# Rotated queries and keys in two float32r parts instead of three bf16 parts, with the order of every engine laid out anew

**Trace summary.** One profiled execution on the slowest core, in us unless ns is written; L12 is line 12 of the kernel. 1 busy time (PEld: TensorE's weight loads), 2 busy tenths in 40 slices (PEclk: granted clock), 3 DMA queues, 4 the chain that ended last, 5 costly groups with the idle time before them and its releaser, 6 DMA issues.

```text
span 177.0 us, 3711 instructions
## 1 busy us (share of the span) xinstructions
PE 150.0 (85%) x1136; PEld 101.7 (57%) x1136; DVE 128.0 (72%) x328; ACT 75.7 (43%) x172; POOL 63.0 (36%) x111
## 2 busy tenths in 40 slices
PE   6529776266979999999999999999999989995870
PEld 2329633115634876565888646674676965973850
DVE  1596899996797797958888874576647664847663
ACT  3331311571643577734266646771455033620310
POOL 6022414991570175400376111658001332006003
PEclk9975999955899999999999999999999999999698
DMA  4913468545513685425547740147740560100101
GB/s 117 302 38 89 141 198 290 151 135 116 146 27 80 201 241 137 127 73 129 161 105 220 224 139 0 32 146 206 220 118 2 168 192 29 34 0 0 59 2 59
DMA packets 21907, 21.47 MB, mean 121 GB/s; under 512 B 3008, under 2 KB 16128, under 8 KB 21888
## 3 DMA queue, kind: packets, MB, share of 16 engines
q1 hardware_dynamic: 21888, 21.24, 42.0%
HBM read 16.22 MB, written 1.05 MB: 98 GB/s over the span
## 4 chain that ended last, share of the span: by engine, by line
PE 40%; issue 25%; POOL 8%; DVE 7%; DMA 5%; SPq 3%; ACT 1%; POOLq 0%; DVEq 0%
PE shared L398 6%; PE sc_ps L571 5%; DMA w_dn<-in_w_dn 5%; PE shared L582 5%; POOL rstd L1123 5%; PE max_ps L543 4%; PE shared L645 3%; DVE mx L997 3%; PE shared L606 2%; POOL veps L1118 2%; SPq L424 2%; PE shared L637 2%; PE shared L676 2%; PE shared L591 1%; PE max_ps L539 1%
## 5 line engine op out<-in xcount | busy, mean ns | idle before, releaser
L997 DVE TENSOR_REDUCE mx<-max_ps 128x2 f32<-128x512 f32 (+1 forms) x48 | 31.1, 683 | 6.3 <-PE max_ps L543 6.3
L720 ACT ACTIVATE probs<-sc_ps 128x512 f32<-128x512 f32 x48 | 26.9, 597 | 14.1 <-PE sc_ps L571 13.9
L1151 POOL TENSOR_SCALAR_AFFINE_SELECT probs<-probs 128x512 f32<-128x512 f32 x32 | 20.5, 652 | 24.1 <-ACT probs L720 23.8
L398 PE MATMUL shared<-w_ex,xg 128*32 128x256 f32 x352 | 22.7, 381 | 0.0
L1118 POOL TENSOR_SCALAR veps<-mv 128x1 f32<-128x1 f32 x24 | 5.9, 244 | 43.7 <-DVE mv L849 43.7
L571 PE MATMUL sc_ps<-q_st,k_st 97*128 97x512 bf16 x48 | 17.2, 416 | 4.2 <-DMA q_st<-neg_mx 3.7
L1140 POOL TENSOR_TENSOR qk_parts<-qk_rest,qk_parts 128x256 bf16<-128x256 f32 (+1 forms) x12 | 8.0, 668 | 32.4 <-ACT qk_parts L741 32.4
L543 PE MATMUL max_ps<-k_st,q_st 96*128 96x128 bf16 (+1 forms) x128 | 18.5, 250 | 0.0
L398 PEld LDWEIGHTS shared<-w_ex,xg 128*32 128x32 f32 x352 | 11.3, 110 | 9.2 <-issue 1.7
L1123 POOL TENSOR_TENSOR rstd<-veps,half_power 128x1 f32<-128x1 f32 x24 | 13.5, 562 | 2.0
L543 PEld LDWEIGHTS max_ps<-k_st,q_st 96*128 96x128 bf16 x128 | 11.5, 100 | 4.0 <-issue 0.8
(11 more groups left out here) (118 smaller groups left out, 322.8 us busy)
## 6 DMA issues: line engine op xcount, KB each, us to landing
w_ex<-in_w_ex SPq DMA_DIRECT2D x44, 256.0 KB, 3.0
q_st<-qk_parts SPq DMA_DIRECT2D x48, 64.0 KB, 2.6
xt<-in_x_t SPq DMA_DIRECT2D x4, 256.0 KB, 3.5
x_bo<-in_x SPq DMA_DIRECT2D x1, 1024.0 KB, 5.9
out<-late SPq DMA_DIRECT2D x8, 128.0 KB, 1.7
k_st<-qk_parts SPq DMA_DIRECT2D x24, 32.0 KB, 2.3
tabs<-in_tabs SPq DMA_DIRECT2D x1, 385.5 KB, 4.8
w_qk<-in_w_qk SPq DMA_DIRECT2D x3, 128.0 KB, 4.3
```

What stands on the lines that cost most here:

```text
L398: last = pe.matmul(ps[TS * t:TS * (t + 1), n * D:(n + 1) * D], lhs[:, k, TS * j:TS * (j + 1)], w_ex[:, (NTILE * b + j) % RING, k, :], star ...
L720: act.activation(probs[:, i, :], sc_ps[n % 2][:, :], ACT.Exp, scale=SCALE)\
L997: dve.tensor_reduce(mx[:, c, int(u > 0), h:h + nh], max_ps[n % 2][:, :].rearrange("p (h k) -> p h k", h=nh), AX.X, ALU.max).then_inc(s["ma ...
L1151: pool.affine_select(out=block_p, in_=block_p, compare_op=ALU.is_ge, fill=0.0, base=0, pattern=[[0, R], [1, P]], channel_multiplier=-1)\
```

**Starting point.**

| what | value |
|---|---|
| time, median of 3 runs | 179.46 us (179.28 to 180.46) |
| the profiled execution: own time, and span of its trace | 178.75 us, 177.0 us |
| TensorE (PE) busy | 150.0 us, 85% of the span |
| VectorE (DVE) busy | 128.0 us, 72% |
| ScalarE (ACT) busy | 75.7 us, 43% |
| GpSimd (POOL) busy | 63.0 us, 36% |
| TensorE by fortieths of the span, in tenths | 6529776266979999999999999999999989995870 |
| `rest` on VectorE, L921 | 12 times, median 0.41 us |
| `mid` on ScalarE, L741 | 12 times, mean 0.42 us |
| `low` on GpSimd, L1140 | 12 times, mean 0.67 us |
| transfers of parts, L424 | 48 to `q_st`, 24 to `k_st` |

**Task.**

```python
q = (x @ Wq + bq).reshape(b, t, 16, 16)
k = (x @ Wk + bk).reshape(b, t, 4, 16)
v = (x @ Wv + bv).reshape(b, t, 4, 16)
q, k = _rope(q, k, t)
scores = einsum('bhtd,bhTd->bhtT', qh, kh) / sqrt(16)      # each key head serves 4 query heads
attn_w = softmax(scores + causal_bias, axis=-1)
attn = attn_w @ v;  x = layernorm(x + attn @ Wo + bo)
x = layernorm(x + expert_of_its_token(x))                  # silu(x W.T) * (x W.T), then W.T, with W = ctx_2048[e]
x = layernorm(x + relu(x @ W_up.T) @ W_down.T + sum(softmax(top2(x @ W_gate.T))) * (x @ W_expert))
```

**Change tried.** Rotated q and k are split into two float32r parts: ScalarE makes `high` (rounded to float32r) and one subtraction makes `low`, on VectorE for batch 0 and on GpSimd for the others. Steps `rest` and `mid` are gone. Three pairs of parts are stacked instead of six, on 48 partitions; key heads 0 and 1 with their query heads lie on partitions 0 to 47, key heads 2 and 3 on 64 to 111. The maximum's row is now float32 and moved in two transfers per batch (one for each half), and the row of ones in `k_st` is filled by two transfers rather than by a memset. The score matmuls read 48 (or 49) partitions of float32r instead of 96 (97) of bf16; their columns stay as they were. ORDER is new for all five engines.

```diff
-QPARTS = (0, 0, 0, 1, 1, 2)
-KPARTS = (0, 1, 2, 0, 1, 0)
+QPARTS = (0, 0, 1)
+KPARTS = (0, 1, 0)
+HALF = 64
+GH = G // 2
...
-        qk_parts = sb("qk_parts", [P, 2, 3, 3, S], BF16)
-        q_st = sb("q_st", [KQ + 1, 2, H, S], BF16)
-        k_st = sb("k_st", [KQ + 1, 3, G, S], BF16)
+        qk_parts = sb("qk_parts", [P, 2, 3, 2, S], F32R)
+        q_st = sb("q_st", [P, 2, HB, S], F32R)
+        k_st = sb("k_st", [P, 3, GH, S], F32R)
...
-        neg_mx = sb("neg_mx", [H, 2, S], BF16)
+        neg_mx = sb("neg_mx", [H, 2, S])
...
+        def low(eng, b, i):
...
+            eng.tensor_tensor(qk_parts[rows, b % 2, i, 1, :], qk_rot[rows, i, :],
+                              qk_parts[rows, b % 2, i, 0, :].bitcast(F32), ALU.subtract)\
+               .then_inc(s[lo_parts(b, i)[0]], 1)
...
+            def move(b, i, part):
+                for half in ((0, 1), (0,), (1,))[i]:
+                    for n in range(NPART):
+                        if (QPARTS if i else KPARTS)[n] == part:
+                            rows = slice(HALF * half + n * HD, HALF * half + (n + 1) * HD)
...
+                            sp.dma_start(dst.bitcast(F32), src.bitcast(F32)).then_inc(moved[i][b % 2], 16)
...
-                        last = pe.matmul(out[:, m, :], q_st[0:KQ, c, R * g + h, q0:q0 + P],
-                                         k_st[0:KQ, b % 3, g, 0:nk], start=False, stop=(h == hs[-1]),
+                        rows = slice(HALF * (g // GH), HALF * (g // GH) + KQ)
+                        last = pe.matmul(out[:, m, :], q_st[rows, c, R * (g % GH) + h, q0:q0 + P],
+                                         k_st[rows, b % 3, g % GH, 0:nk], start=False, stop=(h == hs[-1]),
...
-                    pe.matmul(sc_ps[n % 2][:, :], k_st[:, b % 3, g, k * P:(k + 1) * P],
-                              q_st[:, c, R * g:R * (g + 1), t * P:(t + 1) * P],
+                    rows = slice(HALF * (g // GH), HALF * (g // GH) + KQ + 1)
+                    pe.matmul(sc_ps[n % 2][:, :], k_st[rows, b % 3, g % GH, k * P:(k + 1) * P],
+                              q_st[rows, c, R * (g % GH):R * (g % GH + 1), t * P:(t + 1) * P],
```

```diff
 "sync", before:
-        ("move", 0, 0), ("move", 0, 1), ("move_high", 0, 2), ("move_mid", 0, 2), ("move", 0, 2),
-        ("load_late", 0, 1), ("move_mid", 1, 0), ("move_high", 1, 0), ("move_max", 0, 0), ("move", 1, 0),
 "sync", after:
+        ("move_high", 0, 0), ("move_high", 0, 1), ("move_low", 0, 0), ("move_low", 0, 1), ("move_low", 0, 2),
...
+        ("move_low", 1, 0), ("move_low", 1, 1), ("move_high", 1, 2), ("move_low", 1, 2), ("ones", 0, 0),
+        ("move_max", 0, 0), ("load_late", 0, 1), ("fetch_ex", 0, 0), ("move_high", 2, 0), ("move_max", 1, 0),
```

More of the change, by code:

```diff
@@ L66 @@
 TPG = P // TS
+NGRP = -(-SLOTS // P)
 GROUPS = ((0, 1), (2,))
@@ L84 @@
[L84 to L88, removed]
@@ new lines @@
+        ("fetch_ex", 0, 1), ("fetch_ex", 0, 2), ("move_high", 2, 1), ("move_high", 2, 2), ("move_low", 2, 0),
+        ("move_low", 2, 1), ("fetch_ex", 0, 3), ("move_low", 2, 2), ("fetch_ex", 0, 4), ("fetch_ex", 0, 5),
+        ("fetch_ex", 0, 6), ("fetch_ex", 0, 7), ("fetch_ex", 0, 8), ("move_high", 3, 0), ("move_low", 3, 0),
+        ("move_low", 3, 1), ("fetch_ex", 0, 9), ("fetch_ex", 0, 10), ("fetch_ex", 1, 0), ("move_high", 3, 1),
+        ("move_low", 3, 2), ("fetch_ex", 1, 1), ("move_high", 3, 2), ("fetch_ex", 1, 2), ("fetch_ex", 1, 3),
@@ new lines @@
+        ("fetch_ex", 1, 4), ("move_max", 2, 0), ("fetch_ex", 1, 5), ("fetch_ex", 1, 6), ("fetch_ex", 1, 7),
+        ("fetch_ex", 1, 8), ("fetch_ex", 1, 9), ("fetch_ex", 1, 10), ("fetch_ex", 2, 0), ("fetch_ex", 2, 1),
+        ("fetch_ex", 2, 2), ("fetch_ex", 2, 3), ("fetch_ex", 2, 4), ("move_max", 3, 0), ("fetch_ex", 2, 5),
+        ("fetch_ex", 2, 6), ("fetch_ex", 2, 7), ("fetch_ex", 2, 8), ("fetch_ex", 2, 9), ("fetch_ex", 2, 10),
+        ("fetch_ex", 3, 0), ("fetch_ex", 3, 1), ("fetch_ex", 3, 2), ("fetch_ex", 3, 3), ("fetch_ex", 3, 4),
@@ L96 @@
+        ("store", 0, 0), ("store", 0, 1), ("fetch_ex", 3, 5), ("fetch_ex", 3, 6), ("fetch_ex", 3, 7),
+        ("fetch_ex", 3, 8), ("fetch_ex", 3, 9), ("fetch_ex", 3, 10), ("store", 1, 0), ("store", 1, 1),
+        ("store", 2, 0), ("store", 2, 1), ("store", 3, 0), ("store", 3, 1),
     ),
@@ new lines @@
+        ("probs", 0, 0), ("probs", 0, 1), ("project", 2, 1), ("probs", 0, 2), ("probs", 0, 3), ("probs", 0, 4),
+        ("max", 1, 8), ("max", 1, 9), ("probs", 0, 5), ("probs", 0, 6), ("slots", 0, 0), ("probs", 0, 7),
+        ("max", 1, 10), ("max", 1, 11), ("probs", 0, 8), ("probs", 0, 9), ("slots", 0, 1), ("maxrow", 1, 0),
+        ("probs", 0, 10), ("probs", 0, 11), ("project", 2, 2), ("project", 2, 3), ("pv", 0, 0), ("pv", 0, 1),
+        ("probs", 1, 0), ("probs", 1, 1), ("heads", 0, 0), ("heads", 0, 1), ("project", 3, 0), ("probs", 1, 2),
@@ new lines @@
+        ("attnt", 0, 0), ("probs", 1, 3), ("project", 3, 1), ("probs", 1, 4), ("attnt", 0, 1), ("probs", 1, 5),
+        ("wo", 0, 0), ("wo", 0, 1), ("probs", 1, 6), ("probs", 1, 7), ("max", 2, 0), ("max", 2, 1),
+        ("probs", 1, 8), ("project", 3, 2), ("probs", 1, 9), ("max", 2, 2), ("probs", 1, 10), ("max", 2, 3),
+        ("probs", 1, 11), ("gather", 0, 0), ("gather", 0, 1), ("max", 2, 4), ("max", 2, 5), ("project", 3, 3),
+        ("max", 2, 6), ("max", 2, 7), ("pv", 1, 0), ("pv", 1, 1), ("heads", 1, 0), ("max", 2, 8), ("max", 2, 9),
@@ new lines @@
+        ("heads", 1, 1), ("max", 2, 10), ("max", 2, 11), ("expert", 0, 0), ("expert", 0, 1), ("maxrow", 2, 0),
+        ("max", 3, 0), ("max", 3, 1), ("hidt", 0, 0), ("hidt", 0, 1), ("max", 3, 2), ("attnt", 1, 0),
+        ("max", 3, 3), ("max", 3, 4), ("down", 0, 0), ("down", 0, 1), ("attnt", 1, 1), ("max", 3, 5),
+        ("probs", 2, 0), ("scatter", 0, 0), ("wo", 1, 0), ("wo", 1, 1), ("probs", 2, 1), ("probs", 2, 2),
+        ("max", 3, 6), ("max", 3, 7), ("probs", 2, 3), ("scatter", 0, 1), ("probs", 2, 4), ("probs", 2, 5),
@@ new lines @@
+        ("max", 3, 8), ("max", 3, 9), ("probs", 2, 6), ("probs", 2, 7), ("gather", 1, 0), ("max", 3, 10),
+        ("max", 3, 11), ("probs", 2, 8), ("probs", 2, 9), ("gather", 1, 1), ("x2t", 0, 0), ("probs", 2, 10),
+        ("x2t", 0, 1), ("maxrow", 3, 0), ("probs", 2, 11), ("expert", 1, 0), ("expert", 1, 1), ("pv", 2, 0),
+        ("pv", 2, 1), ("probs", 3, 0), ("gate", 0, 0), ("probs", 3, 1), ("gate", 0, 1), ("probs", 3, 2),
+        ("heads", 2, 0), ("probs", 3, 3), ("heads", 2, 1), ("probs", 3, 4), ("hidt", 1, 0), ("attnt", 2, 0),
@@ new lines @@
+        ("probs", 3, 5), ("hidt", 1, 1), ("probs", 3, 6), ("up", 0, 0), ("probs", 3, 7), ("probs", 3, 8),
+        ("wo", 2, 0), ("attnt", 2, 1), ("probs", 3, 9), ("probs", 3, 10), ("down", 1, 0), ("down", 1, 1),
+        ("probs", 3, 11), ("wo", 2, 1), ("scatter", 1, 0), ("scatter", 1, 1), ("pv", 3, 0), ("pv", 3, 1),
+        ("gather", 2, 0), ("gather", 2, 1), ("x2t", 1, 0), ("x2t", 1, 1), ("heads", 3, 0), ("heads", 3, 1),
+        ("expert", 2, 0), ("expert", 2, 1), ("attnt", 3, 0), ("attnt", 3, 1), ("ffn", 0, 0), ("hidt", 2, 0),
@@ new lines @@
+        ("ffn", 0, 1), ("hidt", 2, 1), ("wo", 3, 0), ("down", 2, 0), ("down", 2, 1), ("wo", 3, 1),
+        ("scatter", 2, 0), ("scatter", 2, 1), ("up", 1, 0), ("gate", 1, 0), ("gate", 1, 1), ("gather", 3, 0),
+        ("gather", 3, 1), ("ffn", 1, 0), ("expert", 3, 0), ("expert", 3, 1), ("ffn", 1, 1), ("hidt", 3, 0),
+        ("hidt", 3, 1), ("x2t", 2, 0), ("x2t", 2, 1), ("down", 3, 0), ("down", 3, 1), ("gate", 2, 0),
+        ("gate", 2, 1), ("scatter", 3, 0), ("scatter", 3, 1), ("up", 2, 0), ("x2t", 3, 0), ("ffn", 2, 0),
@@ L135 @@
+        ("x2t", 3, 1), ("ffn", 2, 1), ("gate", 3, 0), ("gate", 3, 1), ("up", 3, 0), ("ffn", 3, 0), ("ffn", 3, 1),
     ),
@@ new lines @@
+        ("high", 1, 2), ("negate", 0, 0), ("exp", 0, 0), ("exp", 0, 1), ("exp", 0, 2), ("exp", 0, 3),
+        ("exp", 0, 4), ("exp", 0, 5), ("exp", 0, 6), ("exp", 0, 7), ("high", 2, 0), ("slot_row", 0, 0),
+        ("exp", 0, 8), ("exp", 0, 9), ("negate", 1, 0), ("exp", 0, 10), ("exp", 0, 11), ("slot_row", 0, 1),
+        ("w_high", 0, 0), ("w_high", 0, 1), ("high", 2, 1), ("high", 2, 2), ("heads_t", 0, 0), ("heads_t", 0, 1),
+        ("exp", 1, 0), ("exp", 1, 1), ("exp", 1, 2), ("exp", 1, 3), ("attn_t", 0, 0), ("attn_t", 0, 1),
@@ new lines @@
+        ("high", 3, 0), ("exp", 1, 4), ("exp", 1, 5), ("exp", 1, 6), ("exp", 1, 7), ("exp", 1, 8), ("exp", 1, 9),
+        ("exp", 1, 10), ("exp", 1, 11), ("high", 3, 1), ("high", 3, 2), ("xg", 0, 0), ("xg", 0, 1),
+        ("heads_t", 1, 0), ("heads_t", 1, 1), ("silu", 0, 0), ("silu", 0, 1), ("hid_t", 0, 0), ("hid_t", 0, 1),
+        ("negate", 2, 0), ("attn_t", 1, 0), ("y_ex", 0, 0), ("y_ex", 0, 1), ("attn_t", 1, 1), ("exp", 2, 0),
+        ("exp", 2, 1), ("exp", 2, 2), ("exp", 2, 3), ("exp", 2, 4), ("exp", 2, 5), ("exp", 2, 6), ("exp", 2, 7),
@@ new lines @@
+        ("exp", 2, 8), ("exp", 2, 9), ("xg", 1, 0), ("xg", 1, 1), ("x2t_high", 0, 0), ("x2t_high", 0, 1),
```

(125 more changed lines are left out.)

160 lines of the change are left out of this document (41 added, 119 removed), and 16 rows, old and new, of the table ORDER.

**Outcome.** The kernel now needs 13.3% more time.

The kernel after takes 203.58 us (median of 4 runs, 203.19 to 208.51) against 179.37 us for the kernel before on the same chip. It is slower by a ratio of 1.1335 (95% interval 1.1261 to 1.1408). The profiled execution took 203.19 us, its trace spans 201.5 us.

The account below looks back on a forecast made before the run. TensorE was taken as the limit from 53 to 122 us, with VectorE busy 53 of 69 us; from 20 to 46 us TensorE waited on transfers and vector work. Sum: 179.5 - 7 + 3.5 = 176 us, range 170 to 183.

Parts of the forecast that it names:

- The failed step: Score matmuls of 512 and 256 columns: float32r should cost what bf16 does, as float32r passes follow each other every 0.12 us.
- The price of 128 columns: 64 score matmuls of 128 columns: float32r weight loads hold them to about 0.12 us instead of 0.06, adding 4 us.
- the 3 to 4 us forecast: Whole loss forecast for TensorE's score matmuls in float32r: 3 us, perhaps 4, all from those with 128 columns.
- The strongest rival named: Score matmuls: 128 columns cost plain float32 or loads are exposed at type changes; 183 us; slower by over 1%: 0.27.
- The gain: Kernel head and the stretch before the first probabilities: shorter path, fewer transfers ahead and less waiting save 6 to 8 us.
- a shorter head: Before the first scores: two conversion steps leave the path, nine transfers go ahead instead of twelve; saves 2 to 3 us.
- the wait of 3.69 us for the maximum: Before the first probabilities: batch 0's row maximum no longer queues behind late weights, so the wait should mostly go.

**Why the prediction was wrong.**

The prediction was 176 us with a range of 170 to 183; 203.58 us were measured. The main cause of the slowdown is the new form of the score matmuls, 48 partitions and float32r. On 48 partitions their weight loads no longer run while the matmul before is still going: two score matmuls of 256 columns and the mask matmul ahead of them take 0.64 us, where the kernel before took 0.33. In float32r a load is also longer (median 183 ns against 93 in bf16, both on 49 partitions). And with this form TensorE stood at half clock for 51 us. With the new orders kept and both parts of the form undone (96 partitions, bf16) the kernel took 177.34 us; float32r on 96 partitions took 187.49 us and bf16 on 48 partitions 188.34. So each part of the form alone costs 10 to 11 us, both together 26, and the orders are not the cause. The bf16 kernels also leave out the third part of the split and move half the bytes; what is put down to the type includes that.

**The failed step** is the sentence that 512 and 256 columns in float32r cost what bf16 does, because float32r passes of 256 to 264 columns follow each other every 0.12 us. Those passes contract over 128 partitions, and their spacing was taken over for matmuls on 48. There two score matmuls of 256 columns and their mask take 0.64 us instead of 0.33, and one of 512 columns 0.33 instead of 0.22, since each load begins only when its matmul does. On 96 partitions the step would have been nearly right: in float32r the unit of two took 0.36 us.

**The price of 128 columns** was put at 0.06 us more for each of 64 matmuls, 4 us. Four of them took 0.59 us instead of 0.22, so 0.09 us more each, and the unit with its mask 0.92 instead of 0.44 us. On 96 partitions the forecast price held: 0.62 us for the unit, 0.045 us more for each matmul. In sum the 48 units for the row maxima, 16 with four score matmuls and 32 with two, would cost 16 x 0.48 + 32 x 0.31 = 17.6 us more at full clock, and the 48 score matmuls of 512 columns 48 x 0.11 = 5.3 us, if nothing hid them, against the 3 to 4 us forecast.

**How the loss divides** between loads and clock wasn't measured apart; there are estimates. When the second batch came to the end of its attention, at 91 us, the kernel was 16.7 us behind, nearly all of it from the stretch at half clock, where both act. From there to the same point of the fourth batch, at 148 us, the clock was full, and it fell 10.4 us further behind; by the distances above, the score matmuls in between (5 units of four, 11 of two, 24 of 512 columns) cost 5 x 0.48 + 11 x 0.31 + 24 x 0.11 = 8.5 us more, so the loads can account for most of that. For the clock, a unit took 1.05 us at half clock instead of 0.64 and 1.59 instead of 0.92, which makes about 11 us for the units of the first two batches, with the other matmuls of the stretch on top, as far as no wait takes it back. The kernel with two more matmuls in each of those units took 198.78 us in its fastest execution, with 12 us at half clock; less 10.5 us for the added matmuls that is 188 us, which would put the clock at 15 us of the 26 and the rest at 11. Two records stand against taking this as settled: one of the kernel's own executions took 203.91 us with 1.00 as its mean granted clock, and no trace of it is kept to say whether that record is wrong; and the kernel with both parts undone took 176.94 to 177.53 us at mean clocks from 0.924 to 0.967, so not every microsecond at half clock costs time.

**The strongest rival named** was that the weight loads would be exposed at each change of type, at 0.2 us or more for a matmul of 128 columns, with 9 to 10 us lost and a time of 183 us. This is the right kind of cause at less than half the price: the loads are exposed at each score matmul, 23 us by the sum above, and the clock comes on top.

**The gain came in part, and bought little.** Forecast were 6 to 8 us from a shorter head and from the wait of 3.69 us for the maximum. That wait is gone, and TensorE's idle time fell from 27 to 12 us. The head gave 1.2 us of the 2 to 3 forecast (first max unit at 19.40 instead of 20.64 us). With the cheap matmuls of 96 partitions and bf16, the new orders and the shorter split took 177.34 us, 2 us under the kernel before. That kernel waits 7.9 us for parts, since a matmul over 96 partitions needs those of both halves of the heads; what the orders alone would gain wasn't measured.

The Trainium skill, "TensorE: Matmul & The Clock Gate", Part 3 (what overlaps and what doesn't), says that a weight load overlaps with matmuls in flight only where their row groups differ. On 48 partitions the trace agrees: behind a mask matmul on all 128 partitions the load's record began at 87.45 us, 0.01 us ahead of its matmul's. With 96 partitions and bf16 it does not: a load was recorded at 93.08 us, with the start of the mask matmul on the same partitions, 0.11 us ahead of its own matmul. The Trainium skill, "TensorEngine Tiling (Array Packing)", Key Properties, says that a change of tiling mode drains TensorE. No run here shows whether a matmul on 48 partitions counts as another mode. The trace agrees with a cost at the change (mask to first score matmul 0.21 us on 48 partitions, 0.11 on 96), but a second score matmul right behind the first on the same partitions cost 0.22 us as well (two in 0.43 us, 87.46 to 87.89), so a drain would not be all.

**What to carry to other kernels.**

Half the contraction rows saved none of TensorE's time here: the unit of a mask and two score matmuls of 256 columns took 0.53 us on 48 partitions against 0.33 on 96 in bf16, and 0.64 against 0.36 in float32r. So before the rows are cut, look for a matmul with the same partitions, type and columns in a trace, and take its start-to-start distance. An engine shown as 99% busy may be busy at half clock or waiting for its own loads inside the record: count the matmuls per stretch (182 from 20 to 72 us here) beside the busy time and the granted clock. When a forecast fills an idle gap, price the clock of the filled stretch too.

**What the runs showed that was not expected.**

TensorE had less than 0.3 us of recorded waits from 20 to 72 us, and was granted half clock from 20.5 us to the end of that stretch. Time and clock varied together from run to run: one program took 198.78 us at a mean clock of 0.969 and 224.73 us at 0.816.

From 6 to 17 us of the trace after, the granted clock reads 1.00, but float32r matmuls of 256 columns on 128 partitions follow each other every 0.21 us, as they do in the stretch at half clock (0.12 at full). There the record can't be relied on, and the distance between matmuls tells more.

Two score matmuls on different halves can run at once: a max matmul of one batch on partitions 0 to 47 and a probs matmul of another on 64 to 111 started 0.01 us apart, where two on the same half are 0.22 us apart:

```profile
81.46 0.38 PE L573 MATMUL max_ps<-k_st,q_st 48*128 48x256 f32 x1
81.47 0.50 PE L602 MATMUL sc_ps<-q_st,k_st 49*128 49x512 f32 x1
81.68 0.28 PE L573 MATMUL max_ps<-k_st,q_st 48*128 48x256 f32 x1
```

The new order puts only few of them side by side; whether more pairs would pay was not tried.
